# The first sequence around the shared weight set alone, each expert set converted one stage later, the last one in the slots

### What is the reference?

```python
def layer(x):                       # x: 8 sequences x 512 tokens x 256 channels, f32
    xn = layernorm(x)
    g, v, d = xn @ Wg + bg, xn @ Wv + bv, xn @ Wd + bd
    scan = linear_scan(sigmoid(g) * tanh(v), 0.001 + 0.998 * sigmoid(d))   # along the 512 tokens
    scores = sigmoid(xn @ Wr.T + br + bias)          # 8 experts
    weights = top-2 scores of each token, else 0
    routed = sum_e weights[:, e] * (gelu(xn @ W1[e].T + b1[e]) @ W2[e].T + b2[e])
    shared = gelu(xn @ Ws1.T + bs1) @ Ws2.T + bs2    # hidden width 1024
    return x + scan + shared + routed
```

### What was edited?

Sequence b (from 1 on) converts set b in place of b + 1: its layer-1 low part is ready by the end of sequence b and the layer-2 low part at the start of sequence b + 1. Set 1 is no longer loaded early into a free place of W nor converted in sequence 0. The last set (8) is loaded in the sequences' last stage and in slot 0; its squares are taken in slot 1, its high part in slot 4 and its low parts in slots 4 to 7. No slot before FREE may use it.

In the prologue the high part of x is written straight from x in four operations, while VectorE computes xs; the gate's high and low parts are cut at column D into two; VectorE and ScalarE each copy one half of the turned x; projection 0 goes ahead of the logits. The scale is signalled right after it is there (`scale_ok`), the biases' bound and the rest later (`set_ok`). The reduction of b1 over the partitions moves from GpSimd to a matmul by ones. GpSimd makes its index tables ahead of the first rstd. Warm-up matmuls of ones: 88 ahead of the gate's sum and 12 behind it, in place of 24 behind it. The order of the DVE and ACT work of the first sequence is set anew, and the turns of the second sequence's x stand behind the steps 6 and 7.

The diff, cut:

```diff
+FREE = -(-(TOKENS - (E - 1) * (ROWS - 1)) // ROWS)
...
             def load_w(layer_, part, n):
                 c = (KD, KH)[layer_] // 2
-                sp.dma_start(chunks(landing(n, layer_)[:, part * HALF // 2:(part + 1) * HALF // 2], c),
-                             (w1_v, w2_v)[layer_][n][:, part * c:(part + 1) * c, :]).then_inc(
-                                 (early_in if n == 1 else w_in)[layer_][part], 16)
+                sp.dma_start(chunks(stage[layer_][:, part * HALF // 2:(part + 1) * HALF // 2], c),
+                             (w1_v, w2_v)[layer_][n][:, part * c:(part + 1) * c, :]).then_inc(w_in[layer_][part], 16)
...
             load_x(1)
-            for l in range(2):
-                for part in range(2):
-                    load_w(l, part, 1)
...
             def next_weights(n, l, part):
-                sp.wait_ge(stage_used[l][part], n if n > 2 else 1)
+                sp.wait_ge(stage_used[l][part], n)
                 load_w(l, part, n)
             store_xhl(0)
+            for part in range(2):
+                next_weights(1, 0, part)
             for b in range(SEQS):
                 if b:
                     for part in range(2):
-                        next_weights(b + 1, 1, part)
+                        next_weights(b, 1, part)
                     store_base(b - 1)
                 if b + 1 < SEQS:
                     store_xhl(b + 1)
                 if b + 2 < SEQS:
                     sp.wait_ge(r_ok, 2 * b + 2)
                     load_x(b + 2)
-                if b + 2 < NW:
+                if b:
                     for part in range(2):
-                        next_weights(b + 2, 0, part)
+                        next_weights(b + 1, 0, part)
...
+                if s2.n == FREE:
+                    sp.wait_ge(set_ok, NW)
                 set_values(s2)
...
+                if n == 0:
+                    for part in range(2):
+                        next_weights(NW - 1, 1, part)
...
                 projection(0, 0, 4)
                 high_part(0, 1, 0)
                 projection(0, 0, 5)
+                act.wait_ge(spare_out, 64)
+                act.wait_ge(set_ok, 1)
+                gelu_wide(0, 0, 0)
                 high_part(0, 1, 1)
-                act.wait_ge(spare_out, 64)
-                gelu_wide(0, 0, 0)
+                gelu_wide(0, 0, 1)
                 decay(0, 1)
                 score(0)
-                squares(1, 0, 0)
-                gelu_wide(0, 0, 1)
-                squares(1, 0, 1)
                 gelu_wide(0, 0, 2)
+                gelu_wide(0, 0, 3)
                 normed(1, 1)
-                gelu_wide(0, 0, 3)
-                squares(1, 1, 0)
                 gelu_wide(0, 0, 4)
-                squares(1, 1, 1)
                 act.wait_ge(xhl_out, 16)
                 x_high(1)
-                gelu_wide(0, 0, 5)
-                high_part(1, 0, 0)
-                gelu_wide(0, 0, 6)
-                high_part(1, 0, 1)
-                gelu_wide(0, 0, 7)
-                high_part(1, 1, 0)
+                for i in range(5, KH):
+                    gelu_wide(0, 0, i)
                 x_T(1, 1, 0)
-                high_part(1, 1, 1)
-                x_T(1, 1, 1)
...
                 for i in range(KH):
                     gelu_wide(b, u, i)
                     if i in ((1, 2) if last_ else (0, 1)):
-                        squares(b + 1, 1, i - last_)
+                        squares(b, 1, i - last_)
                     if i == 1 and not last_:
                         normed(b + 1, 1 - u)
                     if i == 2 and not last_:
                         act.wait_ge(xhl_out, b * 16 + 16)
                         x_high(b + 1)
                     if 0 <= i - 3 < 4:
-                        high_part(b + 1, (i - 3) // 2, (i - 3) % 2)
+                        high_part(b, (i - 3) // 2, (i - 3) % 2)
...
-            normed(0, 0)
-            x_high(0)
+            act.wait_ge(rs_ok, 1)
+            for t in range(TPB):
+                A(xhl[:, t, 0:D], xt[0][:, t * D:(t + 1) * D], ACT.Identity, bias=shift[:, t:t + 1],
+                  scale=rs[:, t:t + 1]).then_inc(xhi_half if t < TPB - 1 else xhi_ok, 1)
             act.wait_ge(scale_ok, 1)
-            A(gw_flat[:, 0, :], graw, ACT.Copy, scale=scl[:, 0:1]).then_inc(whi_ok, 1)
-            for i in range(2):
-                x_T(0, 0, i)
+            A(gw[:, 0, :, 0:D], chunks(graw, KD)[:, :, 0:D], ACT.Copy, scale=scl[:, 0:1]).then_inc(ghi_half, 1)
+            x_T(0, 0, 0)
+            A(gw[:, 0, :, D:GCOL], chunks(graw, KD)[:, :, D:GCOL], ACT.Copy, scale=scl[:, 0:1]).then_inc(whi_ok, 1)
             for part in range(4):
                 squares(0, part // 2, part % 2)
...
-            def slot(s, turn1=None, turn2=None, first=False):
+            def slot(s, turn1=None, turn2=None, first=False, part_of=None):
                 act.wait_ge(par_in[s.c], (s.n - s.c) * 4 + 16)
                 for j in range(KH):
                     gelu(s, j, first)
+                    if part_of is not None and j in (1, 3, 5, 6):
+                        part_of(NW - 1, *{1: (0, 0), 3: (0, 1), 5: (1, 0), 6: (1, 1)}[j])
...
+            for n in range(1, 5):
+                slot(order(n), order(n + 1), part_of={1: squares, 4: high_part}.get(n))
+            with act.Fori(0, 2) as it:
                 for v in range(4):
-                    slot(ahead(it * 4 + 1 + v, 1 + v), ahead(it * 4 + 2 + v, 2 + v))
+                    slot(ahead(it * 4 + 5 + v, 5 + v), ahead(it * 4 + 6 + v, 6 + v))
...
+                    own.mark(V.tensor_scalar(b1red, ps_y[0][:, 8:8 + NW], 0.5, None, ALU.mult))
                 root_i, pw_i, scl_i = root.bitcast(I32), pw[:, 2:3].bitcast(I32), scl.bitcast(I32)
                 seq(V.tensor_reduce(total, sums.rearrange("p (l q) -> p l q", q=2), AX.X, ALU.add))
                 seq(V.tensor_scalar(total.bitcast(I32), total.bitcast(I32), SMALLEST, 0.5, ALU.max, ALU.mult))
                 seq(V.tensor_scalar(root_i, total.bitcast(I32), EXPONENT, None, ALU.bitwise_and))
-                own.mark(V.tensor_scalar(scl_i[:, 0:2], root_i, -1.0, float((268 - 63) << 23), ALU.mult, ALU.add))
+                V.tensor_scalar(scl_i[:, 0:2], root_i, -1.0, float((268 - 63) << 23), ALU.mult,
+                                ALU.add).then_inc(scale_ok, 1)
                 if n is None:
                     own.mark(V.tensor_scalar(a_gate, root[:, 0:1], 2.0 ** 63 / (TOP * XSCALE), None, ALU.mult))
-                    V.tensor_scalar(a_half, root[:, 0:1], 2.0 ** 62 / (TOP * XSCALE), None,
-                                    ALU.mult).then_inc(scale_ok, 1)
+                    own.mark(V.tensor_scalar(a_half, root[:, 0:1], 2.0 ** 62 / (TOP * XSCALE), None, ALU.mult))
...
+                                ALU.mult).then_inc(set_ok, 1)
...
+            def first_x():
+                dve.wait_ge(rs_ok, 1)
+                for t in range(TPB):
+                    own.mark(V.tensor_scalar(xs[:, t * D:(t + 1) * D], xt[0][:, t * D:(t + 1) * D], rs[:, t:t + 1],
+                                             shift[:, t:t + 1], ALU.mult, ALU.add))
+            def first_low():
+                for i, made in enumerate((xhi_half, xhi_ok)):
+                    t = slice(2 * i, 2 * i + 2)
+                    dve.wait_ge(made, 2 - i)
+                    ins = V.tensor_tensor(xhl[:, t, D:2 * D], chunks(xs, TPB)[:, t, :], xhl[:, t, 0:D], ALU.subtract)
+                ins.then_inc(xhl_ok, 1)
+            def low_turned(b, u):
+                dve.wait_ge(xT_ps, 2 * b + 2)
+                V.tensor_copy(xT[u][:, 2:4, :], chunks(ps_low16[b], 2)).then_inc(xT_ok, 1)
+            def gate_low(cols, made):
+                dve.wait_ge(made, 1)
+                V.scalar_tensor_tensor(out=gw[:, 1, :, cols], in0=chunks(graw, KD)[:, :, cols], scalar=scl[:, 0:1],
+                                       in1=gw[:, 0, :, cols], op0=ALU.mult, op1=ALU.subtract).then_inc(gw_ok, 1)
...
             def opening():
-                for part in range(5):
+                for part in range(4):
                     best_two(0, part)
                 scales(0)
-                variances(1, 1)
+                scan_input(0, 0)
                 for part in range(2):
                     low_part(0, 0, part)
-                scan_input(0, 0)
                 scan(0, 0)
-                for part in range(2):
-                    low_part(0, 1, part)
+                best_two(0, 4)
+                low_part(0, 1, 0)
+                split_wide(0, 0)
+                low_part(0, 1, 1)
+                split_wide(0, 1)
+                variances(1, 1)
+                split_wide(0, 2)
                 scan_input(0, 1)
-                split_wide(0, 0)
                 scan(0, 1)
-                split_wide(0, 1)
+                split_wide(0, 3)
                 places(0, 0)
-                split_wide(0, 2)
+                split_wide(0, 4)
                 dve.wait_ge(bs2_in, 16)
```

(96 more changed lines are left out.)

### What did one profiled run look like?

How to read it: one execution, slowest core, us unless ns; L and a number is a source line. 1 busy time by engine, 2 the same in 40 slices (tenths; PEclk the granted TensorE clock), 3 DMA queues, 4 the chain that set the end, 5 groups by cost and what they waited for, 6 DMA issues and landing times.

```text
span 658.6 us, 19082 instructions
## 1 busy us (share of the span) xinstructions
PE 631.1 (96%) x6090; PEld 501.2 (76%) x6090; DVE 533.6 (81%) x1422; ACT 413.7 (63%) x703; POOL 281.4 (43%) x263
## 2 busy tenths in 40 slices
PE   3899999999999999999999999999999999999994
PEld 3365757575756565788888888899899999999983
DVE  4889898999999989988776768787777877787774
ACT  6997877869696966554545454556555555555552
POOL 3132423223242435554545453534455555555423
PEclk9999999999999999999999999999999999999998
DMA  7616343343526233342424244545757666665732
GB/s 233 227 34 193 97 129 97 128 113 112 142 84 172 77 77 95 98 91 44 76 49 75 50 124 120 127 115 123 197 126 204 167 161 182 146 206 133 227 56 29
DMA packets 69470, 81.27 MB, mean 123 GB/s; under 512 B 25684, under 2 KB 61460, under 8 KB 66568
## 3 DMA queue, kind: packets, MB, share of 16 engines
q1 hardware_dynamic: 54264, 62.35, 30.4%
q0 software_dynamic: 15120, 17.77, 15.7%
HBM read 38.66 MB, written 18.10 MB: 86 GB/s over the span
## 4 chain that ended last, share of the span: by engine, by line
PE 81%; DVE 10%; issue 4%; ACT 2%; DMA 1%; POOLq 0%; DVEq 0%; SPq 0%; POOL 0%; ACTq 0%
PE bank L1319 31%; PE bank L1311 30%; PE bank L1299 6%; PE bank L1347 5%; PE bank L1370 5%; PE bank L1389 2%; DVE W L847 2%; DVE arena L940 1%; DVE arena L941 1%; PE bank L1290 1%; DMA arena<-in_gates 1%; PE bank L1255 1%; ACT W L622 1%; DVE arena L880 1%; ACT arena L655 1%
## 5 line engine op out<-in xcount | busy, mean ns | idle before, releaser
L1319 PE MATMUL bank<-W,arena 128*128 (+1 forms) x2112 | 276.7, 273 | 5.2 <-DVE arena L941 5.2
L1311 PE MATMUL bank<-rows,W 128*128 128x256 f16 (+1 forms) x1728 | 272.5, 296 | 0.9 <-issue 0.8
L666 ACT ACTIVATE arena<-bank,par 128x256 f32<-128x256 f32 (+2 forms) x344 | 169.6, 518 | 140.6 <-PE bank L1311 122.7
L1319 PEld LDWEIGHTS bank<-W,arena 128*128 128x128 f16 x2112 | 202.2, 98 | 40.3 <-issue 5.3
L1311 PEld LDWEIGHTS bank<-rows,W 128*128 (+1 forms) x1728 | 165.7, 98 | 52.4 <-issue 1.4
L580 POOL DMA_INDIRECT out<-arena,slot_adds x71 | 117.1, 1649 | 133.8 <-DVE arena L1202 73.9
L940 DVE TENSOR_SCALAR arena<-arena,par 128x256 f16<-128x256 f32 (+1 forms) x284 | 100.3, 353 | 56.4 <-ACT arena L666 52.1
L941 DVE SCALAR_TENSOR_TENSOR arena<-arena,par 128x256 f16<-128x256 f32 (+1 forms) x284 | 134.0, 472 | 10.1
L518 POOL DMA_INDIRECT lists<-entry,place x64 | 70.8, 1107 | 116.1 <-ACT arena L648 64.4
L1299 PE MATMUL bank<-rows,W 128*128 128x512 f16 x288 | 63.7, 379 | 0.0
L672 ACT ACTIVATE rows<-bank 128x1024 f16<-128x1024 f16 (+2 forms) x43 | 36.1, 840 | 36.3 <-PE bank L1389 34.1
(11 more groups left out here) (185 smaller groups left out, 548.5 us busy)
## 6 DMA issues: line engine op xcount, KB each, us to landing
stage<-in_w SPq DMA_DIRECT2D x32, 512.0 KB, 5.0
stage<-W SPq DMA_DIRECT2D x14, 1024.0 KB
arena<-W SPq DMA_DIRECT2D x8, 1024.0 KB, 5.9
arena<-in_x SPq DMA_DIRECT2D x8, 512.0 KB, 6.1
xhl_rows<-W SPq DMA_DIRECT2D x8, 512.0 KB, 4.4
out<-arena SPq DMA_DIRECT2D x8, 512.0 KB, 5.8
b2row<-in_b SPq DMA_DIRECT2D x22, 128.0 KB, 3.5
arena<-in_b SPq DMA_DIRECT2D x21, 128.0 KB, 3.5
```

Source lines behind the costliest of these rows:

```text
L666: ins = A(h32[k][:, c], ps_e[k][:, c], ACT.Gelu, bias=p[:, 4 + e * i + jj:5 + e * i + jj], scale=p[:, 0:1])
L1311: ins = T.matmul(bank_, weights(w, wp * HALF + c * H + j * P, P), rhs[:, 2 * xp + c, :], start=n == 0, stop=n == 3 * KD - 1)
L1319: ins = T.matmul(banks[t // 2][:, (t % 2) * D:(t % 2 + 1) * D], h[:, hp, t * P:(t + 1) * P], weights(w, (2 + wp) * HALF + j * D, D), start ...
```

### How fast was the old version?

| | |
|---|---|
| median of 3 runs | 668.86 us (667.05 to 669.01) |
| the profiled execution | 660.41 us, span 658.6 us |
| PE busy | 631.1 us (96%) |
| DVE busy | 533.6 us (81%) |
| ACT busy | 413.7 us (63%) |
| POOL busy | 281.4 us (43%) |
| conversion: ACT squares (line 611), 32 in the kernel's page | 1046 ns each |
| conversion: ACT high part (line 622), 32 | 1141 ns each |
| conversion: DVE low part (line 847), 32 | 1278 ns each |
| TensorE idle ahead of steps near the end of sequence 0 | 1.05 us at 49.06, 0.45 us at 51.44 |
| share of the chain that ended last | PE 81%, DVE 10%, issue 4%, ACT 2% |

### Faster or slower?

Slower: a run takes 0.53% more time than it did.

The changed kernel takes 670.71 us (median of nine, 668.46 to 672.4) against 667.96 us (nine, 665.58 to 669.13): ratio 1.0053, 95% interval 1.0035 to 1.0071. It is slower, by 2.75 us between the two medians and by 3.5 us (2.3 to 4.7) by the ratio, where 665.7 us was forecast.

A forecast was written before the change was run, and what follows sets the result against it. The prediction took TensorE, busy for 96% of the span, to bound the kernel. From 668.9 us it took 3.5 us for three terms together and added 0.4 us, giving about 665.7 us, range 662.8 to 668.4.

The forecast's parts named there:

- The start: Prologue and first logits: cutting the gate's conversion at column D lets projection 0 start earlier, about 1.3 us gained.
- Layer 1 and the first layer 2: First sequence: earlier scale, one scan input fewer before the first split, and the GELU moved ahead bring back about 2.2 us.
- The end of the first sequence: TensorE's gaps of 1.05 and 0.45 us go, but the next x's transposes stand right ahead of its logits: no gain.
- The last set's conversion in the slots: Four VectorE and eight ScalarE passes in the slots, mostly hidden in idle time; 0.4 us charged for bursts near the tables.
- The longer warm-up: Prologue: the warm-up matmuls should end about when the gate's sum is ready; at 0.113 us each, some 3 us past it.
- The strongest way to the other side: 88 warm-up matmuls run some 3 us past the gate's sum, squares and tables crowd slots 1 to 4 for 2 us: near 671 us.

The follow-up runs named there:

- the second profile of the kernel before: The kernel before, unchanged, run and profiled once more: 666.72 us median, ratio 1.0011; its profiled execution took 664.75 us.

### Why was the prediction wrong?

The main cause, shown from both sides: SyncE worked its program in order, and the change put two weight loads ahead of the row lists, the small transfers that tell GpSimd which rows to gather for the first slots. The two loads wait until VectorE has converted what lies in their landing buffer (the stage), in the last third of the eighth sequence. The lists were issued at 265.34 in place of 260.78 in the kernel before, although TensorE's last step ahead of the slots began 4.46 us earlier (265.07 in place of 269.53). The gather came late, TensorE stood idle for 6.27 us and then worked at half clock. With the two loads moved behind the lists the changed kernel takes 662.68 us instead of 670.71; with only the wait put into the kernel before, and no load, that takes 674.17 us where the unchanged one beside it took 667.09.

Point by point:

- The start, held to bring 1.3 us by cutting the gate's conversion and taking projection 0 ahead of the logits. Right, a little small. The logits began at 15.07 in place of 15.62, with one projection (1.3 us) already behind them: 1.85 us, and 1.43 against the second profile of the kernel before.
- Layer 1 and the first layer 2, held to come another 2.2 us earlier. Right: layer 2 began at 28.73 in place of 33.13, 4.4 us in all, so 2.55 us for this term (2.43 against the second profile).
- The end of the first sequence, held to give nothing. Right: from the first layer 2 to the second sequence it is 19.61 us in place of 19.63. TensorE's gaps of 1.05 and 0.45 us there are gone, but it now waits 0.79 us for VectorE's copy of the turned x ahead of its logits, and 0.66 us a little before that.
- The last set's conversion in the slots, charged at 0.4 us. Not resolved, but small. From the turning of slot 1's rows to that of the last slot's the changed kernel took 365.2 us, and 366.4 with its two loads moved behind the lists. The kernel before took 359.1 and 364.0 in two profiles, and 364.6 with the wait added; it spreads by more than the difference. By the timed runs, the changed kernel with the two loads moved is 4.4 us faster than the one before (2.8 to 5.8 by the interval), about what its first sequence gives, so little is left for the slots to cost.
- The longer warm-up, held to end about when the gate's sum is ready, with the risk of 3 us. The 88 matmuls took 7.33 us, 0.083 each and not the 0.113 on which the risk rested, and the sum's matmul began at 9.69 in place of 9.26. That is 0.4 us late and covered: VectorE, which takes the sum from there, was busy with x until 10.1.
- The step that failed: what stands against the gain. The only cost in the sum was the last set's conversion in the slots, 0.4 us; the handover from the eighth sequence to the slots stood at nothing, without a reason. The prediction took the moving of the conversion for a matter of VectorE's and ScalarE's busy time, and asked nothing about where the transfer that feeds it now stands in SyncE's program. The diff showed it: the condition `b + 2 < NW`, which kept the eighth sequence free of layer-1 weight loads, became `b`. The missing term was about 7.8 us; with it, 668.0 − 4.4 + 7.8 = 671.4 us, near the 670.7 measured.
- The sum itself: 668.9 − 3.5 + 0.4 is 665.8 and not 665.7, which changes nothing here.

The strongest way to the other side was given as 671 us, near the measured time, but by a late warm-up (3 us) and crowded first slots (2 us). Neither did it: the warm-up's 0.4 us was covered, and the loss went when the two loads were moved, with the conversions left in the slots. That 671 us lies near is luck.

The Trainium skill bears on two of these steps. Its page "TensorE: Matmul & The Clock Gate", section "Step-by-step: what each phase is for", states that "PE is the *only* engine that reorders". The traces agree for SyncE: in the changed kernel it issued nothing between 246.37 and 261.48, with the list loads behind a wait in its program, and sent the first weight load right when VectorE's pass ended (261.45). The same page, section "What's actually happening", says that the throttled clock is the default and that activity releases it, with 1.2 GHz after idling. As to idling, the traces agree: in both kernels with the hole the granted clock is 0.51 behind 6.27 and 6.09 us of idle time, and it is 1.00 in the kernel where the idle times at this place are at most 0.72 us.

### What carries over to other kernels?

Treat an issuing engine's program as one queue, as SyncE's was here, where lists that could be issued at 256.13 went out at 265.34 behind one wait. Where a change adds a transfer to it, ask what the transfer waits for, and what stands behind it that a bounding engine will need. Moving work to a later stage moves its loads as well, and a load that may wait belongs behind the small transfers of the next stage. When the place of a load is doubted, its wait alone, put into the old kernel, prices it without moving a byte.

### What did the runs show that was not expected?

The gap behind the late transfer cost more than its length. From the row transposes of slot 0 to those of slot 1 the changed kernel took 282.45 − 272.83 = 9.62 us and, with its two loads moved behind the lists, 274.78 − 266.50 = 8.28 us. That is 1.3 us more: the transposes and matmuls ahead at the lower clock took about 2 us longer, and a wait for VectorE of about half a microsecond fell away in exchange.

Two profiles of the same kernel before have spans of 658.6 and 662.9 us. Up to slot 0 they differ by 0.55 us, with the second ahead. One part of the later difference is idle time marked "issue", by stretches of 0.2 to 0.4 us, some of it inside a group of six matmuls of one product. In the second profile these stretches come 31.3 to 31.4 us apart, from 452.08 to 608.84. The waits of TensorE between 430 and 640 there:

```profile
PE bank L1311 <- issue: 1.3, 4, 0.4
PE bank L1319 <- issue: 0.4, 2, 0.2
```

The first profile has no such row there, and the changed kernel's has 1.8 us. What the engine lacks in these moments no run here shows.
